# Edge sums turned before their split, and two of the edge products in two row halves of TensorE

### What is the reference?

```python
# x: 100000 x 128, edge_attr_48: 50000 x 48, dst sorted; W1: 176 x 256, W2: 256 x 256, W3: 256 x 128
agg_edge = segment_sum(edge_attr, dst, num_segments=100000)
collected = concatenate([x, agg_edge], axis=1)
h = silu(collected @ W1 + b1)
h = silu(h @ W2 + b2)
delta_u = h @ W3 + b3
x = layernorm(x + (x + delta_u))
```

### What was edited?

The edge sums are no longer split before they are turned. TensorE transposes them as float32, four blocks of 125 nodes; 18 columns beyond the 48 are turned too and not used. ScalarE makes the high part from PSUM into rows 0 to 47 of `aggT`, VectorE the low part into rows 64 to 111. Rows 48 to 63 hold ones, and row 48 of the weights holds the first bias. The product with `w1e_hi` runs over 112 rows. The product of the high part with `w1e_lo` has 49 rows: for the left half of the hidden units it uses rows 0 to 48, for the right half rows 64 to 112 of `agg_dup`, a copy of the high part made by DMA. The first silu becomes one instruction over both halves, without a bias. The turn, the copy and the read of the table come one step earlier.

```diff
+        agg_in = sb("agg_in", [NODES_P, AGG_RING, NODES_J * EDGE_DIM + AGG_PAD])
+        aggT = sb("aggT", [128, 2, GROUP], F32R)
+        agg_dup = sb("agg_dup", [128, 2, GROUP], F32R)
 ...
+                if s.has(2):
+                    sp.wait_ge(agg_hi_ready, s.done(2))
+                    sp.dma_start(agg_dup[LO_ROWS:LO_ROWS + EDGE_DIM, s.slot(2, 2), :].bitcast(F32),
+                                 aggT[0:EDGE_DIM, s.slot(2, 2), :].bitcast(F32))\
+                        .then_inc(dup_landed[s.slot(2, 2)], 16)
 ...
                     pe.wait_ge(x_lo_ready, s.done(0))
-                    pe.wait_ge(aggT_ready, s.done(0))
+                    if s.has(-1):
+                        pe.wait_ge(h1_ready, s.done(-1))
 ...
-                        nc.tensor.matmul(o, w1e_hi[:, cols], aggT[:, d, :], start=False, stop=False)
-                        nc.tensor.matmul(o, w1e_lo[:, cols], aggT[:, d, :], start=False, stop=True)\
-                            .then_inc(l1_done, 1)
-                if s.has(1):
-                    d = (s.off + 1) % 2
-                    pe.wait_ge(agg_split, s.done(1))
-                    if s.has(0):
-                        pe.wait_ge(aggT_ready, s.done(0))
+                    pe.wait_ge(agg_lo_ready, s.done(0))
+                    both = slice(0, LO_ROWS + EDGE_DIM)
+                    for m in range(HALVES):
+                        nc.tensor.matmul(l1_ps[m][:, 0:GROUP], w1e_hi[both, half[m]], aggT[both, d, :],
+                                         start=False, stop=False)
+                    pe.wait_ge(dup_landed[d], s.landed(0, 2))
+                    low, high = slice(0, EDGE_DIM + 1), slice(LO_ROWS, LO_ROWS + EDGE_DIM + 1)
+                    nc.tensor.matmul(l1_ps[0][:, 0:GROUP], w1e_lo[low, half[0]], aggT[low, d, :], start=False, stop=True)
+                    nc.tensor.matmul(l1_ps[1][:, 0:GROUP], w1e_lo[high, half[1]], agg_dup[high, d, :],
+                                     start=False, stop=True).then_inc(l1_done, 1)
+                if s.has(2):
+                    pe.wait_ge(agg_landed[s.slot(2, AGG_RING)], s.landed(2, AGG_RING))
+                    if s.has(1):
+                        pe.wait_ge(agg_lo_ready, s.done(1))
                     for j in range(NODES_J):
-                        last = nc.tensor.matmul(
-                            aggT_ps[0:2 * EDGE_DIM, j * TURNED:(j + 1) * TURNED],
-                            agg_hl[:, d, j, :, :].rearrange("p h c -> p (h c)"),
-                            ident_r[:], start=True, stop=True)
+                        last = nc.tensor.transpose(
+                            aggT_ps[0:TURN_COLS, j * TURNED:(j + 1) * TURNED],
+                            agg_in[:, s.slot(2, AGG_RING), j * EDGE_DIM:j * EDGE_DIM + TURN_COLS],
+                            ident[0:NODES_P, 0:TURNED])
 ...
-                    for m in range(HALVES):
-                        act.wait_ge(l1_done, s.done(0, per=2, plus=m + 1))
-                        nc.scalar.activation(h1[:, m, :], l1_ps[m][:, 0:GROUP], ACT.Silu,
-                                             bias=b1_col[:, m:m + 1]).then_inc(h1_ready, 1)
+                    act.wait_ge(l1_done, s.done(0))
+                    nc.scalar.activation(h1[:], l1_both[:, :, 0:GROUP], ACT.Silu).then_inc(h1_ready, 1)
 ...
-                    nc.vector.tensor_copy(agg_hl[:, d, :, 0, :], agg_in[:, s.slot(2, AGG_RING), :, :])\
-                        .then_inc(agg_hi_ready, 1)
 ...
-                    nc.vector.tensor_tensor(agg_hl[:, d, :, 1, :], agg_in[:, s.slot(2, AGG_RING), :, :],
-                                            agg_hl[:, d, :, 0, :].bitcast(F32), ALU.subtract).then_inc(agg_split, 1)
+                    nc.vector.tensor_tensor(
+                        aggT[LO_ROWS:LO_ROWS + EDGE_DIM, d, :].rearrange("p (j q) -> p j q", j=NODES_J),
+                        aggT_ps[0:EDGE_DIM, 0:NODES_J * TURNED].rearrange("p (j q) -> p j q", j=NODES_J)
+                        [:, :, 0:NODES_P],
+                        aggT[0:EDGE_DIM, d, :].rearrange("p (j q) -> p j q", j=NODES_J).bitcast(F32),
+                        ALU.subtract).then_inc(agg_lo_ready, 1)
```

More of the change, by code:

```diff
@@ L46 @@
 GROUP = NODES_P * NODES_J
-TURNED = NODES_P + 1
+TURNED = NODES_P
 RING = 8
@@ L51 @@
 LAG = 9
+AGG_PAD = 18
+TURN_COLS = EDGE_DIM + AGG_PAD
 NORM_BATCH = 4
@@ L57 @@
 ZERO_PARTS = 30
+WEIGHT_DMAS = 9
 ZERO_PER_FOUR = 5
 CHUNK_PARTS = {2: (0, 1), 3: (2, 3), 4: (), 5: (), 6: (4,), 7: (5,), 8: (6,), 9: (7,), 10: (8,), 11: (9,),
-               12: (), 13: (10, 11), 14: (), 15: (12, 13)}
+               12: (), 13: (10, 11), 14: (), 15: (12,)}
 PART_CHUNKS = len(CHUNK_PARTS)
@@ L126, in build_gnn @@
         ident = sb("ident", [128, 128])
-        ident_r = sb("ident_r", [NODES_P, TURNED], F32R)
         pick = sb("pick", [128, chunks + 1])
@@ L132, in build_gnn @@
         w1x_raw = sb("w1x_raw", [128, HID])
-        w1e_raw = sb("w1e_raw", [2 * EDGE_DIM, HID])
+        w1e_raw = sb("w1e_raw", [LO_ROWS + EDGE_DIM + 1, HID])
         w2_raw = sb("w2_raw", [128, HALVES, HID])
@@ L136, in build_gnn @@
         w1x_hi, w1x_lo = sb("w1x_hi", [128, HID], F32R), sb("w1x_lo", [128, HID], F32R)
-        w1e_hi, w1e_lo = sb("w1e_hi", [2 * EDGE_DIM, HID], F32R), sb("w1e_lo", [2 * EDGE_DIM, HID], F32R)
+        w1e_hi, w1e_lo = (sb(n, [LO_ROWS + EDGE_DIM + 1, HID], F32R) for n in ("w1e_hi", "w1e_lo"))
         w2_hi, w2_lo = sb("w2_hi", [128, HALVES, HID], F32R), sb("w2_lo", [128, HALVES, HID], F32R)
         w3_hi, w3_lo = sb("w3_hi", [128, HALVES, NODE_DIM], F32R), sb("w3_lo", [128, HALVES, NODE_DIM], F32R)
-        b1_col, b2_col = sb("b1_col", [128, HALVES]), sb("b2_col", [128, HALVES])
+        b2_col = sb("b2_col", [128, HALVES])
         silu_probe = sb("silu_probe", [128, 1])
@@ L163, in build_gnn @@
         x_hi, x_lo = sb("x_hi", [128, 2, GROUP], F32R), sb("x_lo", [128, 2, GROUP], F32R)
-        agg_in = sb("agg_in", [NODES_P, AGG_RING, NODES_J, EDGE_DIM])
-        agg_hl = sb("agg_hl", [NODES_P, 2, NODES_J, 2, EDGE_DIM], F32R)
-        aggT = sb("aggT", [2 * EDGE_DIM, 2, GROUP], F32R)
+        agg_in = sb("agg_in", [NODES_P, AGG_RING, NODES_J * EDGE_DIM + AGG_PAD])
+        aggT = sb("aggT", [128, 2, GROUP], F32R)
+        agg_dup = sb("agg_dup", [128, 2, GROUP], F32R)
         h1, h2 = sb("h1", [128, HALVES, GROUP]), sb("h2", [128, HALVES, GROUP])
@@ L210, in build_gnn @@
         zeros = out_rows[:].rearrange("p g j c -> p (g j c)")
-        bank = [ctx.enter_context(nc.psum_tensor(f"bank{i}", [128, 512], F32)) for i in range(8)]
+        l1_both = ctx.enter_context(nc.psum_tensor("l1_both", [128, HALVES, 512], F32))
+        bank = [l1_both[:, 0, :], l1_both[:, 1, :]]
+        bank += [ctx.enter_context(nc.psum_tensor(f"bank{i}", [128, 512], F32)) for i in range(2, 8)]
         l1_ps, l2_ps = bank[0:2], bank[2:4]
@@ L230, in build_gnn @@
         dve_setup, RANGES_DONE, ROWS_DONE, REACH_DONE = sem("dve_setup"), 5, 7, 11
-        NEED_DONE, NEEDS_READY, SETUP_DONE = 13, 14, 15
+        NEED_DONE, NEEDS_READY = 13, 14
+        rows_made, ones_made = sem("rows_made"), sem("ones_made")
         pool_setup = sem("pool_setup")
@@ L244, in build_gnn @@
         out_stored = [sem(f"out_stored{r}") for r in range(OUT_RING)]
-        agg_hi_ready, agg_split, aggT_done, aggT_ready = (
-            sem("agg_hi_ready"), sem("agg_split"), sem("aggT_done"), sem("aggT_ready"))
+        aggT_done, agg_hi_ready, agg_lo_ready = sem("aggT_done"), sem("agg_hi_ready"), sem("agg_lo_ready")
+        dup_landed = [sem(f"dup_landed{r}") for r in range(2)]
         x_hi_ready, x_lo_ready = sem("x_hi_ready"), sem("x_lo_ready")
@@ L257, in build_gnn @@
         assert zeros_n % (2 * ZERO_PARTS) == 0 and zero_cols >= spare_rows * EDGE_DIM // 128 and ZERO_PARTS % ZERO_PER_FOUR == 0
-        front = [Step(0, s, groups) for s in range(-4, 2 * RING)]
+        front = [Step(0, s, groups) for s in range(-5, 2 * RING)]
         tail = [Step(0, s, groups) for s in range(groups - RING, groups + LAG)]
@@ L294, in _ @@
                 load_edges(c, c)
+            sp.wait_ge(rows_made, 1)
             for dst, src in ((w1x_raw[:], W1[0:NODE_DIM, :]),
                              (w1e_raw[0:EDGE_DIM, :], W1[NODE_DIM:, :]),
-                             (w1e_raw[EDGE_DIM:, :], W1[NODE_DIM:, :]),
+                             (w1e_raw[EDGE_DIM:EDGE_DIM + 1, :], b1),
+                             (w1e_raw[LO_ROWS:LO_ROWS + EDGE_DIM, :], W1[NODE_DIM:, :]),
+                             (w1e_raw[LO_ROWS + EDGE_DIM:, :], b1),
                              (w2_raw[:], W2.rearrange("(t p) n -> p t n", p=128)),
                              (w3_raw[:], W3.rearrange("(t p) n -> p t n", p=128)),
-                             (b1_col[:], b1), (b2_col[:], b2), (b3_col[:], b3)):
+                             (b2_col[:], b2), (b3_col[:], b3)):
                 sp.dma_start(dst, src).then_inc(weights_landed, 16)
@@ L335, in step @@
```

(75 more changed lines are left out.)

### What does the profiler show before the change?

How to read it: one execution, slowest core, us unless ns; L and a number is a source line. 1 busy time by engine, 2 the same in 40 slices (tenths; PEclk the granted TensorE clock), 3 DMA queues, 4 the chain that set the end, 5 groups by cost and what they waited for, 6 DMA issues and landing times.

```text
span 1629.2 us, 37042 instructions
## 1 busy us (share of the span) xinstructions
PE 1592.4 (98%) x8289; PEld 1363.3 (84%) x8289; DVE 1462.3 (90%) x4870; ACT 1295.9 (80%) x2152; POOL 992.9 (61%) x549
## 2 busy tenths in 40 slices
PE   8999999999999999999999999999999999999994
PEld 7899888888888888888888888888888888888883
DVE  8799689999998999999899999989999988888986
ACT  3255788888888888888888888888888888888883
POOL 5337888888888888788888878888888200000000
PEclk9599999999999999999999999999999999999997
DMA  6754334545445454444545444454544323223222
GB/s 241 280 178 95 63 51 90 97 97 93 94 94 97 89 95 97 92 93 95 97 89 96 97 92 93 96 96 90 96 98 90 89 87 88 81 85 90 83 65 67
DMA packets 263536, 162.74 MB, mean 100 GB/s; under 512 B 172883, under 2 KB 230722, under 8 KB 263502
## 3 DMA queue, kind: packets, MB, share of 16 engines
q1 hardware_dynamic: 97102, 151.84, 32.1%
q0 software_dynamic: 166400, 10.51, 12.7%
HBM read 81.23 MB, written 80.19 MB: 99 GB/s over the span
## 4 chain that ended last, share of the span: by engine, by line
PE 95%; DVE 3%; DMA 1%; issue 0%; ACT 0%; SPq 0%; DVEq 0%; ACTq 0%
PE bank L619 11%; PE bank L620 11%; PE bank L621 11%; PE bank L604 6%; PE bank L578 6%; PE bank L582 6%; PE bank L580 6%; PE bank L581 6%; PE bank L579 6%; PE bank L606 6%; PE bank L605 5%; PE bank L631 5%; PE bank L513 5%; PE bank L591 4%; PE bank L492 3%; DVE h L788 2%
## 5 line engine op out<-in xcount | busy, mean ns | idle before, releaser
L459 POOL DMA_INDIRECT node_sums<-sums_out,rows_out x400 | 903.2, 2258 | 211.3 <-issue 204.4
L719 ACT ACTIVATE h<-bank,b_col 128x500 f32<-128x500 f32 x400 | 270.8, 677 | 196.0 <-PE bank L621 196.0
L1000 DVE TENSOR_TENSOR h_lo<-h,h_hi 128x500 fp32r<-128x500 f32 x400 | 270.3, 678 | 125.5 <-ACT h_hi L724 122.6
L620 PE MATMUL bank<-h_lo,w_hi 128*128 128x500 f32 x800 | 311.2, 389 | 0.0
L621 PE MATMUL bank<-h_hi,w_lo 128*128 128x500 f32 x800 | 311.2, 389 | 0.0
L619 PE MATMUL bank<-h_hi,w_hi 128*128 128x500 f32 x800 | 311.0, 389 | 0.0
L724 ACT ACTIVATE h_hi<-h 128x500 fp32r<-128x500 f32 x400 | 249.1, 623 | 16.2
L950 DVE TENSOR_SCALAR out_rows<-y_rows,mean,rstd 125x128 f32<-125x128 f32 x800 | 255.5, 374 | 1.1 <-DMA out<-out_rows 1.0
L692 ACT ACTIVATE h<-bank,b_col 128x500 f32<-128x500 f32 x400 | 247.6, 673 | 2.6 <-PE bank L582 1.8
L978 DVE TENSOR_TENSOR h_lo<-h,h_hi 128x1000 fp32r<-128x1000 f32 x200 | 240.1, 1200 | 10.1 <-ACT h_hi L709 9.7
L709 ACT ACTIVATE h_hi<-h 128x1000 fp32r<-128x1000 f32 x200 | 208.2, 1041 | 0.0
(11 more groups left out here) (105 smaller groups left out, 2942.4 us busy)
## 6 DMA issues: line engine op xcount, KB each, us to landing
x_in<-xT SPq DMA_DIRECT2D x200, 250.0 KB, 4.8
out<-out_rows SPq DMA_DIRECT2D x200, 250.0 KB
node_sums<-out_rows SPq DMA_DIRECT2D x30, 625.0 KB, 8.0
agg_in<-node_sums SPq DMA_DIRECT2D x200, 93.8 KB
edges<-edge_rows SPq DMA_DIRECT2D x50, 187.5 KB
node_sums<-sums_out,rows_out POOLq DMA_INDIRECT x400, 4.8
yT<-target_rows SPq DMA_DIRECT2D x2, 195.3 KB
w_raw<-W SPq DMA_DIRECT2D x1, 256.0 KB, 4.5
```

Source lines behind the costliest of these rows:

```text
L459: nc.gpsimd.indirect_dma_start(table, bass.IndirectOffsetOnAxis(ap=rows_out[:, b, u:u + 1], axis=0), sums_out[:, b, u, :], None, bounds_ch ...
L620: nc.tensor.matmul(o, w2_hi[:, t, cols], h1_lo[:, d, t, :], start=False, stop=False)
L719: nc.scalar.activation(h2[:, m, :], l2_ps[m][:, 0:GROUP], ACT.Silu, bias=b2_col[:, m:m + 1]).then_inc(h2_ready, 1)
L1000: nc.vector.tensor_tensor(h2_lo[:, d, m, :], h2[:, m, :], h2_hi[:, d, m, :].bitcast(F32), ALU.subtract).then_inc(h2_lo_ready, 1)
```

### What were the times without the change?

| | before |
|---|---|
| median time | 1624.29 us |
| profiled execution's span | 1629.2 us |
| TensorE busy | 1592.4 us, 98% |
| VectorE busy | 1462.3 us, 90% |
| ScalarE busy | 1295.9 us, 80% |
| GpSimd busy | 992.9 us, 61% |
| chain that ended last | TensorE 95%, VectorE 3%, DMA 1% |

### What was expected?

TensorE was taken as the bound. 1624 - 45 (slot) + 10 (turns) + 24 (changes of form) + 2 (DMA copy) = 1615 us, or 1603 with those changes partly hidden; the forecast was 1608 us, between 1582 and 1636.

### Faster or slower?

The edit cost 2.6% of the run time.

The changed kernel takes 1667.86 us (median of three runs, 1666.78 to 1673.63), the kernel before 1626.32 (median of four, 1623.43 to 1633.19); the ratio over the runs is 1.0264, with a 95% interval of 1.0229 to 1.0298 (the two medians alone give 1.0255).

The account below looks back on a forecast made before the run.

Parts of the forecast that it names:

- The float32 turns: Edge sums turned as float32 transposes instead of fp32r data: 0.05 us a step more, 10 us in all.
- What bounds the kernel: Between 420 and 900 us TensorE is always busy; only shortening its row of work moves the end.
- The saved slot: First layer: one 500-column matmul slot of ten goes if two 48-row products run side by side, 45 us at most.
- The changes of form: TensorE's array switches between whole and two halves twice a step: 0.06 us each, 24 us; 0.03 each if partly hidden.
- strongest way to the other side: Halves don't overlap, or each array change waits for emptying and weights, 0.15 us: about 1651 us; slower by over 1%: 0.18.
- the likeliest case: Whole kernel: a gain to 1608 us, with 0.06 us per array change; chance of faster by over 1%: 0.48.
- sum of 1615: Whole kernel's time from the estimated terms: 1624 - 45 + 10 + 24 + 2 = 1615 us.
- the hard case: Array changes at 0.15 us each, weights not loaded ahead: about 1651 us; slower by over 1% had 0.18.
- The start: The first group now also waits for a copy by DMA: 2 us, an estimate.

### Why was the prediction wrong?

The forecast was 1608 us, a small gain; the measured time is 1668, 2.6% slower. The main cause is the price of going into halves of the array and out again: in a steady step the two products side by side save one slot of 0.23 us and cost 0.33 us, a net loss of 0.10 us a step and 19 us in all. With the same two products made in the whole array, the step fell from 7.31 to 7.21 us and the time, measured once, to 1648.6 us. The float32 turns add some 16 us, and a slower start 9.

What bounds the kernel: right. TensorE was busy for all of a stretch of 480 us before and after, and the time followed its row of work: 0.17 us a step more, 34 us of the 43 by which the profiled executions differ. In the steady steps no wait of TensorE for ScalarE or for the extra copy by DMA shows, and the kernel that kept the copy and its wait but made the products in the whole array had the shorter step.

The saved slot: right. The forecast put it at 0.226 us a step if the halves run side by side, 45 us in all. They do: with both products in the same half the step grew by 0.2 us, from 7.31 to 7.50. The Trainium skill (TensorE: Matmul & The Clock Gate, Part 3: Packing small matmuls) states that matmuls in different row groups start within about 4 ns of each other; the trace agrees as far as its rows tell, with 0.00 to 0.01 us.

The changes of form: the step that failed, in size. The forecast took 0.06 us for each of two changes, from the whole array into halves and back, 0.12 a step and 24 us, from what a plain matmul loses behind the turns. The runs show 0.33 us a step, 64 us in all. The nearest rows were of another thing. Behind the turns the next weights still began to load ahead of their matmul, if only by 0.02 to 0.06 us, while at a change of form they did not: the weight load started with its own matmul, after 0.35 us without one on the way in and 0.24 on the way out. With the same products in the whole array these loads start a slot ahead. The row of a kernel with the pair issued twice splits the cost: 0.09 us before the first pair, 0.11 from it to the second and 0.09 behind that, and some 0.03 more in the turns and the matmul after them. A second pair in the same visit costs 0.23 us, a plain slot, so the price is per visit and not per product. The Trainium skill (TensorEngine Tiling (Array Packing), Key Properties) says that changing the tiling mode drains the engine; the trace fits that, with the 0.35 and 0.24 us without a weight load. How much is the emptying of the array and how much the weights that come late was not separated.

The forecast did name this as its strongest way to the other side, with 0.15 us for each change and 1651 us: 0.30 a step, close to the 0.33 measured, though it gave 0.18 to anything slower by over 1%. It was the likeliest case that was wrong. Its price was less than half of that, with no row of a change of form behind it, and the forecast then went below its own sum of 1615 because the weight loads might hide part of it; the runs show the weight loads coming late instead. The argument for the hard case (a matmul lasts 0.39 us and its slot is 0.23, so what is hidden in a steady row comes into view when the row is broken) had rows behind it.

The float32 turns: right in kind, too small. The forecast had 0.05 us a step and 10 us, though its own rows gave 0.05 for the turns and 0.03 for the matmul behind them; it took less because fewer columns of weights are turned. The kernel before with nothing but the turns changed took a step of 7.21 us instead of 7.13, and 1.05% more time (0.69 to 1.4%), 17 us. Fewer columns of weights hardly help: with 125 of them four turns fill 0.36 us, with 96 or 66, coming from the whole array, 0.35.

The start: right in sign, the wrong cause, and five times too small. The forecast had 2 us for the copy by DMA. The way from the first turn of edge sums to the sixth group's first layer took 31.4 us before and 41.8 after. VectorE's low part of x for a group stood behind the low part of the edge sums of the group after it, and these now depend on a turn that TensorE makes only behind the first layer of the group before it. In a full pipeline that wait is hidden, at the start it is bare: two waits of 2.09 us, and a granted clock of 0.50 from the first of them until after the second (180 to 188 us in the trace). With the low part of x issued first the way took 33.4 us, and the clock stayed at 1.00. The forecast had looked for waits in steady steps only.

Against the sum of 1615 us the halves account for 40 us more, the turns for 6 and the start for 7. The sum with the measured sizes, all in us: 1626 - 45 (slot) + 64 (in and out of halves) + 16 (turns) + 9 (start, less 1 of the part ahead) = 1670, against a measured 1668.

### What carries over to other kernels?

In this kernel small matmuls in row halves of TensorE would pay only if a visit held more of them: a visit costs about 0.33 us and each pair of 500-column products saves 0.23, so one pair loses and, by these numbers, two different pairs in one visit would save about 0.13 us; that was not tried. When a split or a copy moves behind a turn, look where it stands in its engine's order at the first groups, not only in the full pipeline: whatever is queued behind it inherits its wait. And where a strongest counter-case has a row behind it and the likeliest case has only an estimate, take the row.

### What did the runs show of the hardware?

Four float32 transposes of 125 columns fill 0.35 us, four fp32r products of 126 columns 0.31, and the matmul behind them loses 0.08 us against 0.05 on a plain slot.

The granted clock can stay at half for a long time with TensorE fully busy. In the profiled execution of the whole-array kernel (busy time by engine in a stretch, the clock third from the end):

```profile
60.00:160.00 100.00, 100.00 (x398) 92.13 (x397) 55.58 (x384) 30.17 (x59) 38.51 (x24) 0.50 0.57 176
160.00:240.00 80.00, 80.00 (x320) 74.33 (x320) 45.42 (x304) 24.48 (x48) 64.27 (x40) 0.50 0.21 10
```

In the same execution the clock was 0.96 until 40 us and 0.62 from 40 to 44, with TensorE busy for 2.1 of these 4 us; from there until 260 us it was 0.50. In the changed kernel the same code had a clock of 0.93 between 60 and 160 us and 702 matmuls in it, not 398. Nothing in these runs says why.
